# Spreading sample positions over key rows two at a time, on two 64-row groups of the TensorE array

**Profile.** How to read it: one execution, slowest core, us unless ns; L and a number is a source line. 1 busy time by engine, 2 the same in 40 slices (tenths; PEclk the granted TensorE clock), 3 DMA queues, 4 the chain that set the end, 5 groups by cost and what they waited for, 6 DMA issues and landing times. The chain is left out here.

```text
span 2094.7 us, 45283 instructions
## 1 busy us (share of the span) xinstructions
PE 1795.9 (86%) x16160; PEld 1328.7 (63%) x16160; DVE 1376.4 (66%) x3215; ACT 1009.0 (48%) x1911; POOL 632.7 (30%) x915
## 2 busy tenths in 40 slices
PE   7889799987989879898899978998798987988593
PEld 4656667665767567666676666766576765766362
DVE  4545857676676667668675686766676676765565
ACT  4433466334663456524664346633476345652261
POOL 7303442054310633116320344205431072310021
PEclk9999989998999989999999989999899998999555
DMA  6000000000000000000000000000000000000000
GB/s 201 1 1 1 1 2 2 1 16 1 2 2 4 12 1 2 2 15 1 2 2 1 16 1 2 2 1 16 1 2 2 7 10 1 2 2 6 0 2 5
DMA packets 14689, 18.38 MB, mean 9 GB/s; under 512 B 1000, under 2 KB 11656, under 8 KB 14056
## 3 DMA queue, kind: packets, MB, share of 16 engines
q1 hardware_dynamic: 14440, 15.14, 2.4%
HBM read 13.04 MB, written 2.10 MB: 7 GB/s over the span
## 5 line engine op out<-in xcount | busy, mean ns | idle before, releaser
L781 ACT ACTIVATE hit<-ps,keys 96x512 bf16<-96x512 f32 x536 | 344.9, 680 | 119.4 <-PE ps L449 108.7
L449 PEld LDWEIGHTS ps<-tab,hit 96*128 96x128 bf16 x7680 | 298.5, 101 | 94.8 <-issue 37.1
L449 PE MATMUL ps<-uT,pick 96*96 96x512 f16 x640 | 290.8, 457 | 34.4 <-ACT hit L781 24.9
L449 PE MATMUL ps<-tab,hit 96*128 96x32 bf16 x7680 | 296.7, 180 | 0.0
L449 PE MATMUL ps<-pt,VM 96*128 96x128 f32 (+1 forms) x2048 | 288.4, 288 | 9.4 <-ACT pv L718 7.3
L906 POOL TENSOR_TENSOR scratch<-scratch 128x160 f32<-128x160 f32 x256 | 142.9, 559 | 504.0 <-DVE scratch L1190 504.0
L449 PEld LDWEIGHTS ps<-pt,VM 96*128 96x128 f32 (+1 forms) x2048 | 264.9, 203 | 16.5 <-ACT pv L718 12.6
L449 PE MATMUL ps<-xT,w_fc 128*128 128x512 f32 x512 | 243.2, 613 | 24.0 <-ACT hT L753 24.0
L753 ACT ACTIVATE hT<-ps 128x512 f32<-128x512 f32 x256 | 151.2, 597 | 233.3 <-PE ps L449 233.1
L449 PE MATMUL ps<-KM,qT 128*128 128x308 f32 (+1 forms) x512 | 233.5, 547 | 33.0 <-DVE Pq L989 11.2
L843 POOL TENSOR_TENSOR vare<-mv,power 128x4 f32<-128x4 f32 x48 | 9.7, 201 | 787.1 <-DVE mv L960 787.1
(11 more groups left out here) (162 smaller groups left out, 2393.9 us busy)
## 6 DMA issues: line engine op xcount, KB each, us to landing
xin<-in_x_dram SPq DMA_DIRECT2D x8, 256.0 KB, 4.2
w_fc<-in_L_ffn_fc_w_dram SPq DMA_DIRECT2D x1, 2048.0 KB, 23.1
out_dram<-xs SPq DMA_DIRECT2D x16, 128.0 KB, 2.3
late<-in_late_dram SPq DMA_DIRECT2D x1, 1453.0 KB, 11.8
ctxin<-in_ctx_dram SPq DMA_DIRECT2D x8, 154.0 KB
hT<-in_mask_BxS_if_dram SPq DMA_DIRECT2D x1, 1232.0 KB, 13.9
bias<-in_c_bias_dram SPq DMA_DIRECT2D x1, 1024.0 KB, 8.7
pick<-in_c_pick_dram SPq DMA_DIRECT2D x1, 720.0 KB, 18.4
```

The lines of the kernel that those rows point to most:

```text
L449: return pe.matmul(o, lhsT, rhs, start=start, stop=stop)
L781: act.activation(hit[:, j % NHIT, :], ap(("hit", j))[0:NKP, :], ACT.Relu, bias=hitbias[:, :]).then_inc(em(("hit", j)), 1)
```

**Timings so far.**

| | before |
|---|---|
| median of 3 runs | 2095.16 us |
| profiled execution | 2096.47 us |
| its span | 2094.7 us |
| mean granted TensorE clock | 0.909 |
| PE busy | 1795.9 us (86%) |
| DVE busy | 1376.4 us (66%) |
| ACT busy | 1009.0 us (48%) |
| POOL busy | 632.7 us (30%) |

**Computes.**

```python
off = einsum('bqd,ed->bqe', Qp, Woff) + boff            # H=16 heads, NK=5 samples
loc_x = mod(ref + off + loc, sign_lens)
ix = ((loc_x / (key_len - 1) * 2.0 - 1.0 + 1.0) * key_len - 1.0) / 2.0
x0 = floor(ix); dx = ix - x0; i0 = x0; i1 = i0 + 1
sk = 0.5 * ((1 - dx) * gather_pad0(Kh, i0) + dx * gather_pad0(Kh, i1))
sv = 0.5 * ((1 - dx) * gather_pad0(Vh, i0) + dx * gather_pad0(Vh, i1))
attn = softmax(einsum('bhqd,bhqkd->bhqk', Qh / sqrt(HD), sk))
ctx = einsum('bhqk,bhqkd->bhqd', attn, sv)
```

**Modification.** The positions of a half of the heads (40 samples) are laid out as 20 even samples and their squares on rows 0 to 39, and 20 odd samples and their squares on rows 64 to 103. `spread` now issues two matmuls, one on each group of 64 rows, for samples j and j + 1, into banks 4 and 5; each contracts over 40 rows where it was 96. Both banks are waited for ahead of the two. The pairs are (0, 1), (2, 3), ...: an even head issues three (the last with the next head's first sample), in its slots 0, 2 and 4, an odd head two, in slots 0 and 2. The gathers stay in their slots. ScalarE follows the order of the pairs.

```diff
+PAIR = HHS // 2
+def pairs_of(h):
+    return [j for j in range(0, HS, 2) if j // NS == h]
...
-        pick = sb("pick", [NKP, HHS, NKP], F16)
+        pick = sb("pick", [P, PAIR, NKP], F16)
-        uT = sb("uT", [NKP, 2, T], F16)
+        uT = sb("uT", [P, 2, T], F16)
-        uu = area(4 * B * HS, [B, 2, 2 * HHS])
+        uu = area(4 * B * HS, [B * 2, 2, P // 2])
...
             def spread(g, j):
                 pe.wait_ge(em(("hit", j)), bank_free(g, ("hit", j)))
-                mm(ap(("hit", j))[0:NKP, :], pick[:, j % HHS, :], uT[:, j // HHS, :]).then_inc(wr(("hit", j)), 1)
+                pe.wait_ge(em(("hit", j + 1)), bank_free(g, ("hit", j + 1)))
+                half, n = divmod(j, HHS)
+                for t in range(2):
+                    rows = slice(t * P // 2, t * P // 2 + 2 * PAIR)
+                    name = ("hit", j + t)
+                    mm(ap(name)[0:NKP, :], pick[rows, n // 2, :], uT[rows, half, :]).then_inc(wr(name), 1)
...
                     for n in range(NS):
-                        if h < H:
-                            spread(g, h * NS + n)
+                        if h < H and n % 2 == 0 and n // 2 < len(pairs_of(h)):
+                            spread(g, pairs_of(h)[n // 2])
                         if 1 <= h <= H:
                             gather(g, h - 1, *work[2 * n])
                             gather(g, h - 1, *work[2 * n + 1])
...
-                    for n in range(NS):
-                        j = h * NS + n
-                        if h < H and not (n == VN and h in VECTOR_ROW):
+                    for j in [k + t for k in (pairs_of(h) if h < H else []) for t in range(2)]:
+                        if not (j % NS == VN and h in VECTOR_ROW):
...
-                    halves = ia.rearrange("p b (s j) -> p b s j", s=2)
-                    ts(uu[:, :, :, 0:HHS], halves, float(NCTR), ALU.subtract)
-                    dve.tensor_tensor(uu[:, :, :, HHS:2 * HHS], uu[:, :, :, 0:HHS], uu[:, :, :, 0:HHS], ALU.mult)\
+                    halves = ia.rearrange("p b (s n t) -> p (b s) t n", s=2, t=2)
+                    u, u2 = [uu[:, :, :, n * PAIR:(n + 1) * PAIR] for n in range(2)]
+                    ts(u, halves, float(NCTR), ALU.subtract)
+                    dve.tensor_tensor(u2, u, u, ALU.mult)\
                        .then_inc(uu_ready.sem, 1)
...
-    for j in range(HHS):
-        pick[j, j, :] = 2 * key
-        pick[HHS + j, j, :] = -1
+    for j in range(PAIR):
+        pick[:, j, j, :] = 2 * key
+        pick[:, PAIR + j, j, :] = -1
```

More of the change, by code:

```diff
@@ L642, in second @@
                         for b in range(B):
-                            m = pe.transpose(ap(("uT", half))[0:2 * HHS, b * P:(b + 1) * P], uu[:, b, half, :],
-                                             ident[:, :])
+                            m = pe.transpose(ap(("uT", half))[:, b * P:(b + 1) * P],
+                                             uu[:, 2 * b + half, :, :].rearrange("p t k -> p (t k)"), ident[:, :])
                         m.then_inc(wr(("uT", half)), 1)
@@ L773, in second @@
                     for half in range(2):
-                        take(g, ("uT", half), uT[0:2 * HHS, half, :], ap(("uT", half))[0:2 * HHS, :])
+                        take(g, ("uT", half), uT[:, half, :])
                 elif step[0] == "head":
                     h = step[1]
-                    for n in range(NS):
-                        j = h * NS + n
-                        if h < H and not (n == VN and h in VECTOR_ROW):
+                    for j in [k + t for k in (pairs_of(h) if h < H else []) for t in range(2)]:
+                        if not (j % NS == VN and h in VECTOR_ROW):
                             act.wait_ge(wr(("hit", j)), product_done(g, ("hit", j)))
@@ L1316, in constants @@
     key = np.arange(NKP) - 1 - NCTR
-    pick = np.zeros((NKP, HHS, NKP), np.float16)
-    for j in range(HHS):
-        pick[j, j, :] = 2 * key
-        pick[HHS + j, j, :] = -1
+    pick = np.zeros((2, P // 2, PAIR, NKP), np.float16)
+    for j in range(PAIR):
+        pick[:, j, j, :] = 2 * key
+        pick[:, PAIR + j, j, :] = -1
+    pick = pick.reshape(P, PAIR, NKP)
     head = np.arange(D) // E
```

**Predicted.** TensorE was taken as nearly full where the change acts; pair waits added 96 us, saved streams already counted, less a sixth for absorption: about 80 us, so 2175 us, slower by 3.8%, range 2118 to 2210.

**After the run.** Run time went up by 12.4%.

| | before | after |
|---|---|---|
| median | 2097.03 us (4 runs) | 2353.17 us (4 runs, 2351.98 to 2355.12) |
| span of the profiled execution | 2094.7 us | 2350.8 us |
| mean granted TensorE clock | 0.909 | 0.809 |
| matmuls waiting for a hit eviction (ScalarE + VectorE) | 24.9 + 8.6 us | 145.3 + 61.8 us |
| time at the half clock | 382 us | 901 us |

The change makes the kernel slower: the ratio is 1.124, with a 95% interval of 1.1219 to 1.1262. That is 256 us, where 80 had been forecast.

What follows compares the result with a forecast made beforehand.

Steps and rivals of the forecast that it cites:

- The stall: In the heads, each pair waits for both banks: round trip about 1.85 us, the average head gaining 0.75 us.
- The clock: Sum over the heads: 8 groups of 16 at 0.75 us each give 96 us; no clock change was mentioned.
- The saved streams: In the spreads, two row groups running at once save one stream per pair, at most 60 to 70 us.
- The absorption: Around the heads, little of the 96 us is absorbed, TensorE being busy; a sixth off leaves about 80 us.

**Why the prediction was wrong.**

The 256 us have two causes that overlap, and each of them alone costs nearly as much as both. One is the paired schedule, in which two spreads (the products that lay the sample positions over the key rows) are issued together after a wait for both banks: alone, on the whole array and in the old layout, it made the kernel 237 us slower (2329.6 us). The other is the layout on 64-row groups, between matmuls over all rows: alone, with one spread to a slot and almost no waits, it made the kernel 230 us slower (2322.1 us). Both lengthen the heads, and with both TensorE's granted clock falls (0.909 before, 0.809 after), which lengthens all its other work too. Of the whole change, 162 us lie in the heads and 94 us outside, where nothing was changed and nothing waits longer. To take back only one of the two changes would give back little: 19 us for the row groups (256 - 237), 26 us for the pairs (256 - 230).

Point by point, as the prediction had it:

- **The stall: right in kind, too small.** It said that a pair must wait for both banks, so that a round trip, from one pair's start to the next, takes about 1.85 us, of which gathers fill only some 0.7. At the full clock the trace after has 1.85 us with a wait of 0.74. Odd heads, with two pairs, were put at 3.2 us and even heads, with three, at 4.3 us or more, 0.75 us over before on average; two that ran at or nearly at the full clock took 3.13 and 4.72 us, on average 1.0 us over the 2.90 us of before, each counted from matmul start to matmul start. The even head was under-sized by 0.4 us: its third pair stands behind VectorE's eviction, a round trip of 2.09 us with VectorE's weighting of the gathered rows ahead of it. And the sum took every head for one that stands between attention steps: where two heads adjoin, they take 9.3 to 9.8 us together instead of 6.0 to 7.0, 70 us in all, a part of it through the clock. The last 16 heads, at the half clock before and after, grew by 1.15 us each; taken for all 128 that is an estimate of 147 us, where the prediction had 96.
- **The clock: the step that failed.** The added time was worked out as 8 groups of 16 heads, 96 us, which priced every head, and all the rest of the kernel, at the clock of before. The mean granted clock went from 0.909 to 0.809. The levels in the trace are 1 and 0.5, so time at 1.2 GHz, twice what the mean lacks to 1, rose from 18% to 38% of the span, about 380 to 900 us. An even head at the half clock takes 5.30 us instead of 4.72, and work outside the heads, which the change leaves alone, grew by 94 us without waiting longer: the value products from 288.4 to 323.8 us and the scores from 233.5 to 269.2 us.
- **The saved streams: put at 60 to 70 us at most, in fact less than nothing.** Pairs do run at once, 0.42 us for two as for one. But the trip is set by ScalarE: with two spreads one after the other on the whole array it was 1.82 us, on row groups 1.85. And going to a row group and back costs time by itself: one matmul of 40 rows and 32 columns added to each slot of the kernel before made a slot (one spread and 12 gathers) 0.76 us long instead of 0.60, and the kernel 171 us slower (2266.5 us, clock 0.852). The prediction had no term for it. The Trainium skill has it, in TensorEngine Tiling (Array Packing), Tiling Modes: a change of tiling mode, as against a change of tile within a mode, drains TensorE. The traces agree: that added matmul starts 0.108 us after the one ahead of it and holds the next back by 0.119 us, where gathers start 0.025 us apart; and a slot with single spreads on row groups took 0.74 us at the full clock, with waits for ScalarE of only 15.6 us in the whole kernel.
- **The absorption: a sixth of the 96 us was taken off; in fact time was added.** The waits did fall inside heads, as it said, but the work behind them ran slower rather than catching up.

The clock fell in two ways. With waits and no row groups (the paired schedule on the whole array) it was 0.845. With row groups or visits to them and almost no waits it was 0.814 (single spreads on row groups) and 0.852 (the short matmul of 40 rows). Filling the waits of the changed kernel with 2112 matmuls that nothing reads raised the clock from 0.809 to 0.835 and took 21 us off, though TensorE was busy for 92.5 us more; so the idle time is shown to be one cause of the clock's fall, and not the only one. The Trainium skill describes the like in TensorE: Matmul & The Clock Gate, "A second HAM failure mode: psum-queue depth-cycling": short idle times between groups of matmuls, as PSUM banks are cycled, make the clock swing between its two levels. The trace after agrees, with waits of 0.7 to 1.0 us between pairs and a clock of 0.67 over the 90 us of the heads against 1.00 in the experts (the feed-forward products) behind them.

Why the row groups lower the clock while the profile shows TensorE 88% busy is not settled. One reading is that an array being drained does no work, though its matmuls' records cover the time; it is only argued. Another is that whatever makes the heads longer lowers the clock, as the spreads and gathers go with the half clock by themselves: in the kernel before, where the last 16 heads stand alone, TensorE was busy for 56 of 60 us at a clock of 0.50. No run here separates the two.

How much of the 256 us is clock and how much is waiting and the change of rows can be put only roughly. The 94 us outside the heads are clock. The estimate of 147 us for the heads without a change of the clock would leave 109 us for the clock in all.

**What to carry to other kernels.**

Two products that are issued together into two banks that alternated before have no second buffer left; count the round trip of both evictions, and keep each product's wait at that product (here that gave back 123 us on the whole array). Between matmuls over all rows each visit to a row group costs, here about 0.15 us at the full clock and the clock besides; whether long runs in one mode pay for it, no run here shows. When two changes are tried together and the kernel gets slower, run each alone: here either one hides nearly all that the other costs. When a change adds short waits of TensorE, in a kernel that sits near the full clock, price the work that the change does not touch at the half clock too.

**What the runs showed of the hardware.**

- Two matmuls of 40 rows x 512 columns on rows 0 to 39 and 64 to 103, into two banks, took 0.42 us together at the full clock and 0.66 at the half; two over 96 rows took 0.60 and 1.06.
- A visit to a 64-row group between matmuls over 96 rows lengthened a slot from 0.60 to 0.76 us with 32 columns streamed; with 512 columns, in the place of the spread, the slot was 0.74 us.
- Work added to an idle TensorE made the kernel faster (2353.2 to 2331.9 us, one run) as the mean clock rose from 0.809 to 0.835.
- A kernel whose TensorE is 88% busy by the profile can have the lower clock: 0.814 with single spreads on row groups, against 0.909 before at 86%. The last heads of the kernel before ran at 0.50 with TensorE busy for 56 of 60 us.
